# A recurrent mixing and expert layer on one core: order of the first batch's loads, bank of the row sums, and the last routed unit in two column halves

## What was changed

There are six edits. (1) The first half of batch 0's x is loaded as two tiles on two queues (SyncE's and ScalarE's), and the statistics wait for each tile. (2) In the first batch `down_hi` is loaded behind the four rests instead of ahead of them, and ScalarE squares the second channel half before it negates `down_hi`. (3) The sums of squares go to `wide[1]` instead of `aux`; in batch 0 TensorE makes them behind unit (1, 1), and the transposition no longer waits for `meansq`. (4) VectorE's order in batch 0 changes: `pair_squares` is split off, the second mixing of tile 0 follows the first directly, `mean_square` is read after mixing (1, 0). (5) ScalarE's `normalise(1)` moves behind `unit_act(0, 1, 1)`. (6) In the last batch unit (3, 1) is computed as two halves of 256 columns in banks of their own, with silu, product and mixing by halves, and the transposition of the last tile goes ahead of that tile's first products instead of behind them.

```diff
@@ -143,11 +143,16 @@
         rec_ps = [proj[:, 0:H]] * (NT - 1) + [gate_ps[0][:, 0:H]]
         ffn_ps = [proj[:, H:2 * H]] * (NT - 1) + [up_ps[0][:, 0:H]]
 
+        sums_ps = wide[1]
+
+        half_gate_ps = [gate_ps[1][:, 0:FW // 2], wide[0][:, 0:FW // 2]]
+        half_up_ps = [up_ps[1][:, 0:FW // 2], wide[1][:, 0:FW // 2]]
+
         HALF = T // 2
         HT = NT // 2
         LAST = NB - 1
 
-        x_half_loaded = sem("x_half_loaded")
+        x_tile_loaded = [sem(f"x_tile_loaded{j}") for j in range(T // P // 2)]
         x_loaded = [sem(f"x_loaded{b}") for b in range(NB)]
         router_loaded = sem("router_loaded")
         rec_loaded = [sem(f"rec_loaded{w}") for w in range(3)]
@@ -224,6 +229,10 @@
         up_ready = [sem(f"up_ready{u}") for u in range(NU)]
         act_ready = [sem(f"act_ready{u}") for u in range(NU)]
         basis_ready = [sem(f"basis_ready{u}") for u in range(NU)]
+        half_gate_ready = sem("half_gate_ready")
+        half_up_ready = sem("half_up_ready")
+        half_act_ready = sem("half_act_ready")
+        half_basis_ready = sem("half_basis_ready")
         mix_steps = sem("mix_steps")
         mixedps_ready = sem("mixedps_ready")
         mixedThi_ready = sem("mixedThi_ready")
@@ -268,7 +277,7 @@
 
         @block.sync
         def _(sp):
-            sp.dma_start(x_sb[0][:, 0:HT], x_v[0][:, 0:HT]).then_inc(x_half_loaded, 16)
+            sp.dma_start(x_sb[0][:, 0], x_v[0][:, 0]).then_inc(x_tile_loaded[0], 16)
             sp.dma_start(x_sb[0][:, HT:], x_v[0][:, HT:]).then_inc(x_loaded[0], 16)
             for w in range(3):
                 sp.dma_start(rec_st[:, w], rec_w[w]).then_inc(rec_loaded[w], 16)
@@ -320,13 +329,13 @@
             for w in range(2 * NU):
                 rou_round(w)
             half_rstd(1)
-            nc.gpsimd.dma_start(down_hi[:], down_w).then_inc(downhi_loaded, 16)
             for w in range(2):
                 pool.wait_ge(rouneg_ready, w + 1)
                 rou_rest(w)
             for w in range(2, 2 * NU):
                 pool.wait_ge(rouneg2_ready, w - 1)
                 rou_rest(w)
+            nc.gpsimd.dma_start(down_hi[:], down_w).then_inc(downhi_loaded, 16)
             pool.wait_ge(table_stored, 16)
             for b in range(NB):
                 pick(b, 0)
@@ -348,6 +357,7 @@
 
         @block.scalar
         def _(sc):
+            sc.dma_start(x_sb[0][:, 1], x_v[0][:, 1]).then_inc(x_tile_loaded[1], 16)
             sc.dma_start(amps_sb[:], amps.rearrange("e (k c) -> e k c", c=2)).then_inc(small_loaded[0], 16)
             sc.dma_start(escale_sb[:], escale).then_inc(small_loaded[1], 16)
             sc.dma_start(gnorm_sb[:], gnorm).then_inc(small_loaded[2], 16)
@@ -422,6 +432,10 @@
                 if j > 0:
                     sc.wait_ge(basis_ready[u], b * NT + j)
                 nc.scalar.activation(act[u][:], gate_ps[u][:], ACT.Silu).then_inc(act_ready[u], 1)
+
+            def half_act(h):
+                sc.wait_ge(half_gate_ready, h + 1)
+                nc.scalar.activation(act[1][:, h * FW // 2:(h + 1) * FW // 2], half_gate_ps[h], ACT.Silu).then_inc(half_act_ready, 1)
 
             def take_mixedT(b, j):
                 sc.wait_ge(mixedps_ready, b * NT + j + 1)
@@ -458,15 +472,14 @@
                         shared_act(0, d)
                     square(0, 0)
                     unit_act(0, 0, 0)
+                    square(0, 1)
                     sc.wait_ge(downhi_loaded, 16)
                     nc.scalar.activation(down_lo[:], down_hi[:].bitcast(fp32), ACT.Copy, scale=-1.0).then_inc(downneg_ready, 1)
-                    square(0, 1)
                     unit_act(0, 0, 1)
                     for d in range(DC):
                         gated_high(0, d)
                     for d in range(DC):
                         shared_high(0, d)
-                    normalise(1)
                 else:
                     for d in range(DC):
                         for j in range(d * HT, (d + 1) * HT):
@@ -491,6 +504,8 @@
                 unit_act(b, 1, 0)
                 take_mixedT(b, 0)
                 unit_act(b, 1, 1)
+                if b == 0:
+                    normalise(1)
                 unit_act(b, 2, 0)
                 take_mixedT(b, 1)
                 if b < LAST:
@@ -502,11 +517,13 @@
                     whole(b + 1, 1)
                 unit_act(b, 3, 0)
                 take_mixedT(b, 2)
-                unit_act(b, 3, 1)
                 if b < LAST:
+                    unit_act(b, 3, 1)
                     take_mixedT(b, 3)
                     take_logits(b + 1)
                 else:
+                    half_act(0)
+                    half_act(1)
                     take_mixedT(b, 3)
 
         @block.vector
@@ -583,10 +600,11 @@
                 nc.vector.scalar_tensor_tensor(gated[:, d], gs[:, d], gnorm_sb[:, d:d + 1], state[:, d], ALU.mult,
                                                ALU.mult).then_inc(gated_ready, 1)
 
+            def pair_squares(b, d):
+                dve.wait_ge(state2_ready, (b * DC + d + 1) * SQ)
+                nc.vector.tensor_tensor((pair0, pair1)[d], state2[:, 2 * d], state2[:, 2 * d + 1], ALU.add).then_inc(pair_ready, 1)
+
             def sum_squares(b):
-                for d in range(DC):
-                    dve.wait_ge(state2_ready, (b * DC + d + 1) * SQ)
-                    nc.vector.tensor_tensor((pair0, pair1)[d], state2[:, 2 * d], state2[:, 2 * d + 1], ALU.add).then_inc(pair_ready, 1)
                 wait_apart(dve, pair_ready, b * DC + DC)
                 nc.vector.tensor_tensor(sumsq, pair0, pair1, ALU.add).then_inc(sumsq_ready, 1)
 
@@ -647,10 +665,24 @@
                         nc.vector.scalar_tensor_tensor(m[:], basis[u][:, k * P:(k + 1) * P], c, m[:], ALU.mult,
                                                        ALU.add).then_inc(mix_steps, 1)
 
+            def half_mix(h):
+                b, j, u = LAST, NT - 1, 1
+                s = slice(h * FW // 2, (h + 1) * FW // 2)
+                dve.wait_ge(half_up_ready, h + 1)
+                dve.wait_ge(half_act_ready, h + 1)
+                nc.vector.tensor_tensor(basis[u][:, s], act[u][:, s], half_up_ps[h], ALU.mult).then_inc(half_basis_ready, 1)
+                dve.wait_ge(half_basis_ready, h + 1)
+                m = mixed[j % 2]
+                for k in range(h * UK // 2, (h + 1) * UK // 2):
+                    kk = u * UK + k
+                    dve.wait_ge(mix_steps, b * MIX + NK * j + kk)
+                    nc.vector.scalar_tensor_tensor(m[:], basis[u][:, k * P:(k + 1) * P], coef[:, j, kk:kk + 1], m[:], ALU.mult,
+                                                   ALU.add).then_inc(mix_steps, 1)
+
             def mean_square(b):
                 dve.wait_ge(sumsqps_ready, b + 1)
                 nc.vector.tensor_scalar(meansq[:].rearrange("p (h t) -> p t h", h=2),
-                                        aux[:, 0:NT].rearrange("p (t h) -> p t h", h=2), 0.25 / H, RMS_EPS, ALU.mult,
+                                        sums_ps[:, 0:NT].rearrange("p (t h) -> p t h", h=2), 0.25 / H, RMS_EPS, ALU.mult,
                                         ALU.add).then_inc(meansq_ready, 1)
 
             def mixed_low(b, j):
@@ -677,8 +709,9 @@
             dve.wait_ge(sides_ready, 1)
             nc.vector.memset(sides[0:64, 0:1], 1.0).then_inc(sides_ready, 1)
             nc.vector.memset(sides[64:P, 1:2], 1.0).then_inc(sides_ready, 1)
-            dve.wait_ge(x_half_loaded, 16)
-            tile_stats(0, slice(0, HT))
+            for j in range(HT):
+                dve.wait_ge(x_tile_loaded[j], 16)
+                tile_stats(0, slice(j, j + 1))
             moments(0, slice(0, HT))
             half_norm(0)
             dve.wait_ge(x_loaded[0], 16)
@@ -730,6 +763,7 @@
                     shared_mul(0, 1)
                     tile_stats(1, slice(HT, NT))
                     moments(1, slice(0, NT))
+                    pair_squares(0, 0)
                     coefs(0, 0)
                 else:
                     for d in range(DC):
@@ -748,26 +782,31 @@
                     gated_low(b, 0)
                     gated_low(b, 1)
                     shared_mul(b, 1)
+                    for d in range(DC):
+                        pair_squares(b, d)
                     sum_squares(b)
                     coefs(b, 0)
                     if b < LAST:
                         normal_offset(b + 1)
                 mix(b, 0, 0)
+                mix(b, 0, 1)
                 if b == 0:
+                    for d in range(DC):
+                        gated_low(0, d)
+                    pair_squares(0, 1)
                     sum_squares(0)
-                mix(b, 0, 1)
-                mean_square(b)
-                if b == 0:
-                    for d in range(DC):
-                        gated_low(0, d)
                     normal_offset(1)
+                else:
+                    mean_square(b)
                 for d in range(DC):
```

(51 more changed lines are left out.)

## What the kernel has to compute

```python
xn = layernorm(x)                                            # 4 x 512 x 256
# recurrent part
gate = sigmoid(xn @ Wf.T); v = silu(xn @ Wi.T) * (1 - gate)
o = scan over tokens of  o[t] = gate[t] * o[t-1] + v[t]
g = xn @ Wg.T
rec = ((o * rsqrt(mean(o*o) + 1e-5)) * gnorm_w * silu(g)) @ Wo.T
# expert part: 128 experts share one basis and differ in 8 mixing weights
probs = softmax(xn @ w_router); top 4, renormalised -> topk_w
basis = silu(xn @ w_gate) * (xn @ w_up)                      # tokens x 8 x 128
mix = p / sum(p),  p = amplitudes[...,0]**2 + amplitudes[...,1]**2
ffn = sum over the 4 experts of  topk_w * escale * ((mix[e] . basis) @ w_down)
shared = (silu(xn @ sh_gate) * (xn @ sh_up)) @ sh_down
out = x + rec + ffn + shared
```

## The kernel as it stood

| | |
|---|---|
| median of 3 runs | 204.21 us (204.12 to 204.33) |
| time of the profiled execution | 203.63 us |
| its span in the trace | 201.8 us |
| TensorE matmul (PE) busy | 195.4 us, 97% |
| VectorE (DVE) busy | 161.3 us, 80% |
| ScalarE (ACT) busy | 103.6 us, 51% |
| GpSimd (POOL) busy | 87.7 us, 43% |
| chain that ended last | PE 78%, DVE 8%, DMA 6%, POOL 3% |
| `x_sb` first half, issued at 0.73 us | landed 3.04 us later |
| `down_hi` / `down_lo`, from issue to landing | 9.6 us / 6.3 us |

### Its profile

One profiled execution on the slowest core, in us unless ns is written; L12 is line 12 of the kernel. 1 busy time (PEld: TensorE's weight loads), 2 busy tenths in 40 slices (PEclk: granted clock), 3 DMA queues, 4 the chain that ended last, 5 costly groups with the idle time before them and its releaser, 6 DMA issues.

```text
span 201.8 us, 3157 instructions
## 1 busy us (share of the span) xinstructions
PE 195.4 (97%) x1056; PEld 166.2 (82%) x1056; DVE 161.3 (80%) x452; ACT 103.6 (51%) x211; POOL 87.7 (43%) x94
## 2 busy tenths in 40 slices
PE   6999998999999999999999999999999999999994
PEld 6799877778898888888898888888899888888883
DVE  2899979699687897978777988897688478897774
ACT  2487996633239698126119699314417787121120
POOL 1816879870005888800003788730001787740000
PEclk9999999999999999999999999999999999999999
DMA  4999945300004000000005000000001000000001
GB/s 122 381 409 276 208 72 79 56 7 27 26 28 134 2 2 3 3 26 5 26 0 162 2 3 2 3 4 26 26 3 55 4 2 2 3 2 29 5 22 52
DMA packets 9232, 11.62 MB, mean 58 GB/s; under 512 B 3200, under 2 KB 7424, under 8 KB 9216
## 3 DMA queue, kind: packets, MB, share of 16 engines
q0 software_dynamic: 3488, 5.77, 13.6%
q1 hardware_dynamic: 5152, 5.51, 8.1%
q10 hardware_dynamic: 576, 0.14, 0.3%
HBM read 9.32 MB, written 2.10 MB: 57 GB/s over the span
## 4 chain that ended last, share of the span: by engine, by line
PE 78%; DVE 8%; DMA 6%; POOL 3%; issue 2%; ACT 2%; DVEq 0%; ACTq 0%; POOLq 0%
PE gate_ps L890 19%; PE up_ps L890 18%; PE wide L809 12%; PE proj L816 9%; PE up_ps L809 4%; PE gate_ps L809 4%; DVE mixed L647 3%; DMA mix_table<-mixw 3%; PE wide L832 3%; POOL picked L310 2%; PE up_ps L816 2%; DMA picked<-mix_table,rank 2%; DVE basis L632 2%; DMA x_sb<-x 2%; PE wide L824 1%
## 5 line engine op out<-in xcount | busy, mean ns | idle before, releaser
L310 POOL DMA_INDIRECT picked<-mix_table,rank x64 | 69.0, 1078 | 81.1 <-DVE rank L561 61.6
L424 ACT ACTIVATE act<-gate_ps 128x512 f32<-128x512 f32 x32 | 19.1, 597 | 61.4 <-PE gate_ps L890 61.3
L647 DVE SCALAR_TENSOR_TENSOR mixed<-basis,coef,mixed 128x128 f32<-128x128 f32 x112 | 39.5, 353 | 4.0
L632 DVE TENSOR_TENSOR basis<-act,up_ps 128x512 f32<-128x512 f32 x32 | 21.9, 685 | 13.3 <-ACT act L424 13.3
L890 PE MATMUL gate_ps<-rou_hi,xT_hi 128*128 128x512 f32 x64 | 26.7, 417 | 0.7 <-DVE basis L632 0.4
L890 PE MATMUL gate_ps<-rou_hi,xT_lo 128*128 128x512 f32 x64 | 25.4, 396 | 0.0
L890 PE MATMUL up_ps<-rou_hi,xT_hi 128*128 128x512 f32 x64 | 25.3, 395 | 0.0
L890 PE MATMUL up_ps<-rou_hi,xT_lo 128*128 128x512 f32 x64 | 25.3, 395 | 0.0
L890 PE MATMUL up_ps<-rou_lo,xT_hi 128*128 128x512 f32 x64 | 25.2, 393 | 0.0
L890 PE MATMUL gate_ps<-rou_lo,xT_hi 128*128 128x512 f32 x64 | 25.2, 393 | 0.0
L890 PEld LDWEIGHTS gate_ps<-rou_hi,xT_hi 128*128 128x128 f32 x64 | 12.0, 188 | 3.9 <-issue 1.3
(11 more groups left out here) (209 smaller groups left out, 466.8 us busy)
## 6 DMA issues: line engine op xcount, KB each, us to landing
rou_hi<-routed_w POOLq DMA_DIRECT2D x4, 512.0 KB, 7.4
rou_lo<-routed_w POOLq DMA_DIRECT2D x4, 512.0 KB, 8.7
out<-out_sb SPq DMA_DIRECT2D x16, 128.0 KB, 1.7
x_sb<-x SPq DMA_DIRECT2D x3, 512.0 KB, 3.8
picked<-mix_table,rank POOLq DMA_INDIRECT x64, 2.3
rec_st<-rec_w SPq DMA_DIRECT2D x3, 256.0 KB, 5.6
down_hi<-down_w POOLq DMA_DIRECT2D x1, 640.0 KB, 9.6
down_lo<-down_w POOLq DMA_DIRECT2D x1, 640.0 KB, 6.3
```

The source lines that it names most:

```text
L310: nc.gpsimd.indirect_dma_start(picked[:, j, e], None, table, bass.IndirectOffsetOnAxis(rank8[:, j, e:e + 1], 0)).then_inc(picked_loaded[j] ...
L424: nc.scalar.activation(act[u][:], gate_ps[u][:], ACT.Silu).then_inc(act_ready[u], 1)
L632: nc.vector.tensor_tensor(basis[u][:], act[u][:], up_ps[u][:], ALU.mult).then_inc(basis_ready[u], 1)
L647: nc.vector.scalar_tensor_tensor(m[:], basis[u][:, k * P:(k + 1) * P], c, m[:], ALU.mult, ALU.add).then_inc(mix_steps, 1)
```

## Expected

The prediction took TensorE to bound the kernel, with VectorE setting its last first-batch wait. Order 1.3, head 0.1 and end 0.1 us summed to 1.5 us saved, giving 202.7 us, range 202.2 to 203.6.

## Measured

Run time went down by 0.62%.

The changed kernel takes 203.07 us (median of 20 runs, 202.73 to 205.21) against 204.48 us for the kernel before beside it (203.88 to 205.19). The ratio is 0.9938 with a 95% interval of 0.9918 to 0.9957, so it is faster by 1.27 us, with bounds of 0.88 and 1.68 us (these are 1 minus the ratio, times 204.48). The span of its profiled execution is 201.0 us instead of 201.8 us. This smaller difference needs a word: the profiled execution of the kernel before took 203.63 us, less than any of its 20 timed runs.

A forecast was written before the change was run, and what follows sets the result against it.

The forecast's parts named there:

- VectorE sets the transposition of tile 1 in the first batch, and what counts is how much earlier that comes: First batch: TensorE's last idle ends at 43.78 us with VectorE's mixing of tile 1; after that it runs without a gap.
- The order saves 1.3 us of VectorE's chain: VectorE, first batch: 1.58 us idle goes, second mixing starts 0.7 us earlier, sums and mean return 1.0 us; net 1.3 us.
- The gathers set VectorE's start, and it comes about 0.1 us earlier: First batch: gathers behind the table store set VectorE's start, so perhaps 0.1 us of the head's gain reaches its chain.
- The way to slower: `down_hi` lands after 30 us and holds ScalarE: First batch: late `down_hi` delays second mixing and `down_lo` by 2 us, time 204.7 us; chance of slower 0.05.
- The first gap of 0.28 us, the wait for the last rest, goes: TensorE, first batch: rests no longer queue behind `down_hi`, so the 0.28 us gap goes, but into the wait for VectorE.
- The head gives 0.2 us, of which 0.1 us arrives: Kernel start: loading x by two queues gains 0.2 us, of which perhaps 0.1 us reaches VectorE's chain.
- The end gives 0.1 us, because the twelve products now follow the transposition: Last tile: VectorE's halves end near 197.0 instead of 197.4 us; twelve products (1.4 us) still follow, so TensorE gains about 0.1 us.
- The sum: Whole kernel: 1.3 us from the order, 0.1 from the head and 0.1 from the end make 1.5 us.

## Afterwards

### Why the prediction was right, and which of its terms were off

**The main cause.** The gain comes from the order of work in the first batch. With only that order changed (the second mixing of tile 0 directly behind the first, the sums of squares behind it and in a bank of their own, the normalisation of the next batch moved out of ScalarE's way) the kernel took 0.9929 of the time before (interval 0.9903 to 0.9956), 1.45 us less. The whole change took 0.9938 (0.9918 to 0.9957), 1.27 us less. What each part of that order is worth was not measured apart. The last unit in halves measured 0.9991 (0.9970 to 1.0011) alone, x by two queues 0.9997 (0.9983 to 1.0011), and `down_hi` behind the rests 1.0046 (1.0027 to 1.0066), which is slower.

**VectorE sets the transposition of tile 1 in the first batch, and what counts is how much earlier that comes.** The second half is right. In all eight traces the stretch from that transposition to the last addition to the output is 155.18 to 155.40 us, while the transposition itself moves between 42.81 and 45.62 us. All but 0.22 us of the differences between these traces lies ahead of it. The first half holds for the kernel before. In the changed kernel VectorE and TensorE came level: the mixing ended at 43.08 us and the transposition started at 43.14 us without a wait, after two earlier waits for VectorE (0.84 and 0.71 us).

**The order saves 1.3 us of VectorE's chain.** Right in mechanism, too small. From the first use of gathered weights to the transposition of tile 1 the kernel before took 14.98 us and the changed kernel 13.07 us, 1.9 us less. Of this 1.22 us lie ahead of `gated_lo` (5.92 to 4.70 us), where the prediction had 0.7 us, because it let ScalarE's silu hold the second mixing back until about 31.7 us. The silu ended at 31.35 us and VectorE, which started late, came to its second product only at 32.57 us, so all of the moved work counted. The rest is the idle time of 1.58 us in front of `mixedT_lo`, which is gone as forecast, less 0.9 us for the sums that came back behind `gated_lo` and the mean behind them, where 1.0 us was forecast. With the order alone, 1.5 us were saved (13.47 us), because there TensorE and not VectorE came last: the mixing ended at 42.56 us and the transposition started at 42.81 us.

**The gathers set VectorE's start, and it comes about 0.1 us earlier.** The second half is the step that failed. The prediction weighed `down_hi` behind the rests (the four adding loads of the low routed weights) only for its own landing and for the wait on the last rest. It did not see that the gathers are issued behind it by the same engine. VectorE used the first gathered weights at 30.07, 30.31 and 30.58 us in the three kernels with `down_hi` behind the rests, and at 28.80, 29.34, 29.46, 29.70 and 29.71 us in the five with it ahead; in the one at 29.71 us it did not wait for them, since it had itself been held up by a late load of the second batch's x. Counted from the issue of the last gather that it needs, they came after 4.61, 4.99 and 5.12 us with `down_hi` behind, and after 3.66 to 4.37 us in the four traces with it ahead that show such a wait. In the old order that delay goes through to the end: the load order alone cost 0.94 us. There VectorE started at 30.58 us and tile 1 was transposed at 45.62 us, against 29.70 and 44.68 us in a trace with the loads and the order of the kernel before. The traces agree with the Trainium skill, page "DMA: Bandwidth & Descriptors", section "SWDGE vs HWDGE vs iDMA", which has one queue for all that GpSimd issues: on the page of either kernel one queue (q0) carries 5.77 MB, as much as GpSimd's loads and gathers add up to. In the changed kernel the plain load drains from about 26 to 28.3 us and the gathered weights, issued by 26.4 us, are used at 30.07 us. That the gathers wait their turn behind the load is read from these times; the trace does not show the single transfers.

**The way to slower: `down_hi` lands after 30 us and holds ScalarE.** It did not come about. ScalarE took `down_hi` at 29.59 us without a wait.

**Why the load order costs nothing that can be measured in the changed kernel.** With the new order and `down_hi` ahead, TensorE waited 0.81 us for the last rest and 0.29 us for `down_lo`, 1.10 us. With the new order and `down_hi` behind (x by one queue as well, the last unit in halves) it waited 0.65 and 0.62 us for VectorE, 1.27 us. The ratios are 0.9929 and 0.9921 with overlapping intervals; one kind of wait took the other's place. The changed kernel with nothing but `down_hi` put ahead again says the same, 0.9939 (0.9911 to 0.9968) against 0.9938. These intervals would hide a cost of some 0.5 us. In the old order three of TensorE's four waits were for VectorE already, so a later VectorE moved the end one for one.

**The first gap of 0.28 us, the wait for the last rest, goes.** It went, into a wait for VectorE as forecast (0.84 us), but its size was that of one execution. Two kernels with the old order and `down_hi` ahead, one of them with x by two queues, showed 1.18 and 1.25 us for that wait. The profiled execution of the kernel before was quicker than all 20 runs timed beside the changed kernel. So the two traces first compared show 0.64 us at the transposition of tile 1, about half of the measured gain, and hardly less waiting (1.55 against 1.70 us). Against the other two traces, whose four waits are 2.61 and 2.68 us together, the changed kernel waited 1.1 us less.

**The head gives 0.2 us, of which 0.1 us arrives.** The first transposition of x came 0.36 us earlier (6.17 against 6.53 us), but the kernel with the two queues alone is at 0.9997, and the changed kernel without them at 0.9921 is not slower than the one with them. No gain was found; up to 0.35 us is what the interval of the first leaves. The Trainium skill, page "DMA: Bandwidth & Descriptors", section "Issuing engines are not separate DMA queues", says that issuing from several engines saves only the sequencer's issue time. Here x's two tiles were still taken up 0.35 us earlier (3.45 against 3.80 us), and no earlier end was found. Whether the second queue or the smaller loads did that was not separated.

**The end gives 0.1 us, because the twelve products now follow the transposition.** Right in the traces: the last transposition comes 0.55 us earlier, counted from that of tile 2, and the last addition 0.09 us earlier. The timed runs (0.9991, 0.9970 to 1.0011) cannot tell 0.1 us from nothing. That the transposition's new place eats the rest was read from the traces; the halves with the old place of the transposition were not run.

**The sum.** 1.5 us were forecast, 1.27 us measured. It holds a term too small by 0.6 us (the order) and one that was missed (the gathers). The three traces with the old order and `down_hi` ahead start VectorE at 29.32 us on average, the changed kernel at 30.07 us, 0.75 us later. By this estimate the order's 1.9 us, less 0.75 us, plus 0.1 us at the end make 1.25 us. That the two errors nearly cancel is luck, and the forecast time owes its closeness to it.

**What stays open.** In two executions with x by two queues the second batch's x was taken up at 15.20 and 16.30 us, and in a third at 14.00 us, near the 14.19 to 14.34 us without them. What makes it late was not found. Of the changed kernel's 20 timed runs 17 took at most 203.62 us and three took 204.31, 204.86 and 205.21 us; whether a late x is behind those is not known.

### What to carry to other kernels

List everything that the issuing engine sends behind a load before you move that load later; a small gather at the end of the queue can be the critical one. Ask of a moved load both who waits for it and who now waits behind it, and price the second under the order of work that will be in force. A single trace gives the wait on a loaded DMA system only as one sample: read such a wait from several executions before a sum rests on it.

### What the runs showed of the hardware

The same wait for the last of four adding loads was 0.28, 1.18 and 1.25 us in three executions with the same order of GpSimd's loads, the third with x by two queues, with the granted clock at 1.00, 1.00 and 0.999. While the adding loads of 0.5 MB each ran, the DMA engines moved about 200 GB/s, against about 400 GB/s for the plain loads around them. In the kernel before their busy share was 0.9 or more in all but one of the slices of 0.45 us from 13 to 26 us, whichever kind of load ran.
